# Packed attention, reordered first experts and a rebuilt expert-choice tail in a two-layer transformer kernel

## What was changed

The softmax attention becomes `attend_softmax`. Even heads lie in array rows 0 to 63 and odd heads in rows 64 to 127, seven constant rows of the stack mask later 32-blocks of keys, and 32 by 32 mask matmuls (`shade`) do the diagonal. Three pairs of PSUM banks are shared by scores and maxima, which run three units ahead; the maxima are taken 1024 wide. The Taylor attention becomes `attend_taylor`; its loads are as before. The first experts route two of eight chunks before the first expert and the rest later, and sum the down projection transposed. The norms use an integer seed and Newton steps on VectorE. In the tail, scores lie as 32 token blocks by expert on the partitions, the search counts 256 columns on each, indices come from one-hots of 16 and of 32 slots, each gathered row carries its scores, and there is one sum buffer. Most loops are written out. The core of the diff:

```diff
+def load_stacks(sp, b, stacks, scratch, done):
+    s, t0 = 2 * b % BUFS, T * (b % 2)
+    for name, st, sc in (("q", stacks[0], scratch[0]), ("k", stacks[1], scratch[1])):
+        src = sc[b // 2, :, :, :].rearrange("s (d h) t -> (s d) h t", h=H)
+        for m in range(2):
+            for s0, part, n in RUNS0[name]:
+                r0 = 64 * m + HD * s0
+                sp.dma_start(st[r0:r0 + HD * n, s:s + 2, :, :].rearrange("p s i t -> p (s i) t"),
+                             src[HD * part:HD * (part + n), m:H:2, t0:t0 + T]).then_inc(done, 16)
...
+def attend_softmax(nc, io, stacks, scratch, v_all, xn, norm, consts, wo, bo):
...
+                def fill(u, f):
...
+                    if f < 2:
+                        for i in range(2):
+                            for m in range(2):
+                                nc.tensor.matmul(bank(p, m)[:, T * i:T * i + T], qst[rows(m, fill_rows), s, 2 * f + i, P:2 * P],
+                                                 kst[rows(m, fill_rows), s, 2 * f + i, :], start=i == 0, stop=False,
+                                                 skip_group_check=True)
...
+                def shade(f):
+                    p, n, k0 = (1, 0, 2)[f], (2, 2, 4)[f], (P, P, 0)[f]
+                    for m in range(2):
+                        for b in range(4):
+                            here = slice(32 * b, 32 * b + 32)
+                            out = bank(p, m)[here, :].rearrange("p (h k) -> p h k", h=n)[:, :, k0 + 32 * b:k0 + 32 * b + 32]
+                            last = nc.tensor.matmul(out, ident_bf[:, here], tri4[:, 0:n, here], start=False, stop=True,
+                                                    skip_group_check=True)
+                    last.then_inc(s_af, 1)
...
+                for u in range(-LEAD, NU + 2):
+                    here, ahead, back = 0 <= u < NU, u + LEAD < NU, 0 <= u - 1 < NU
+                    b = (u - 3) // 2 if u % 2 == 1 and u >= 3 else None
+                    if here:
+                        scores(u, 0)
+                    if ahead:
+                        fill(u, 0)
+                    if here:
+                        scores(u, 1)
+                    if ahead:
+                        shade(0)
+                    if back:
+                        weighted(u - 1)
+                    if ahead:
+                        fill(u, 1)
+                        shade(1)
+                    if 0 <= u + 2 < NU:
+                        transpose_max(u + 2)
+                    if b is not None:
+                        transpose_att(b)
+                    if here:
+                        scores(u, 2)
+                    if ahead:
+                        fill(u, 2)
+                        shade(2)
+                    if back:
+                        turn_out(u - 1)
+                    if b is not None:
+                        project(b)
...
+                def reduce(w, f):
...
+                        nc.vector.reduce_max(mx[:, w % 2, :, 2 * f:2 * f + 2, 1:2],
+                                             pair[p][:, :].rearrange("p (m h k) -> p m h k", m=2, h=2), AX_X).then_inc(s_mx, 1)
...
 def expert_layer0(...):
-                    for t in range(4):
-                        last = nc.tensor.matmul(ps_d[:, t * P:(t + 1) * P], act[:, e % 2, t * P:(t + 1) * P], wdh[:, e, :],
-                                                start=False, stop=e == E - 1, skip_group_check=True)
+                    nc.tensor.matmul(ps_d[:, :], wd[:, e, :], act[:, n % 2, :], start=False, stop=e == E - 1,
+                                     skip_group_check=True).then_inc(s_dn, 1)
+                def turn_sums(c):
+                    pe.wait_ge(s_dc, c + 1)
+                    after(pe, s_wT, min(c + 2, NCH))
+                    for t in range(4):
+                        last = nc.tensor.transpose(ps_r[:, t * P:(t + 1) * P], dT[:, t * P:(t + 1) * P], ident[:, :])
+                    last.then_inc(s_dt, 1)
...
+def invert_root(nc, ve, sem, var, x, t, out):
...
+    step(nc.vector.tensor_scalar(x, var, EPS, None, ALU.add))
+    step(nc.vector.tensor_scalar(t.bitcast(I32), x.bitcast(I32), 1, None, ALU.logical_shift_right))
+    step(nc.vector.tensor_scalar(out.bitcast(I32), t.bitcast(I32), -1.0, float(RSQRT_SEED), ALU.mult, ALU.add))
+    for _ in range(3):
+        step(nc.vector.tensor_tensor(t, out, out, ALU.mult))
+        step(nc.vector.scalar_tensor_tensor(t, t, -0.5, x, ALU.mult, ALU.mult))
+        step(nc.vector.scalar_tensor_tensor(out, t, 1.5, out, ALU.add, ALU.mult))
...
 def choose_tokens(...):
+                        last = nc.tensor.matmul(ps_s[32 * g:32 * g + 32, 0:T], wgp[:, j, :], x3T[:, c % 2, T * i:T * i + T],
+                                                start=j == 0, stop=j == 3, skip_group_check=True)
...
-                        last = v.tensor_tensor(hit[:, j, :, :], score[:, :, :], wide(cand[:, j, :, :]), ALU.is_ge)
-                    bit(last)
-                    v.reduce_sum(count[:, :, :, :].rearrange("p j e o -> p (j e) o"),
-                                 hit[:, :, :, :].rearrange("p j e t -> p (j e) t"), AX_X).then_inc(s_cnt, 1)
+                    step(v.tensor_scalar(cand[:, :], table[:, 3 * r:3 * r + 3], thr[:, 0:1], None, ALU.add))
+                    for j in range(3):
+                        v.tensor_scalar(hit[:, j, :], score[:, :], cand[:, j:j + 1], 0.0, ALU.is_ge, ALU.add,
+                                        accum_out=count[:, j:j + 1]).then_inc(s_cnt, 1)
+                    ve.wait_ge(s_tot, r + 1)
+                    step(v.tensor_scalar(flag[:, :], ps_c[:, 0:3], CAP - 0.5, 0.0, ALU.is_ge, ALU.add, accum_out=reached[:, :]))
+                    step(v.scalar_tensor_tensor(thr[:, :], reached[:, :], 0.25 ** (r + 1), thr[:, :], ALU.mult, ALU.add))
...
+                for i in range(SLOTA):
+                    v.tensor_scalar(hot_a[:, :, i, :], high[:, :].rearrange("p (t e) -> p t e", e=E), float(SLOTB * i), row[:, 0:1], ALU.is_equal, ALU.mult).then_inc(s_hot, 1)
+                for i in range(SLOTB):
+                    v.tensor_scalar(hot_b[:, i, :], low[:, :], float(i), None, ALU.is_equal).then_inc(s_hot, 1)
...
 def expert_layer1(...):
+                def scatter(e):
+                    pool.wait_ge(s_ow, e + 1)
+                    after(pool, s_sc, 64 * e)
+                    for a in range(4):
+                        nc.gpsimd.indirect_dma_start(out=sum_d,
+                                                     out_offset=bass.IndirectOffsetOnAxis(ap=idx[:, a, e:e + 1], axis=0),
+                                                     in_=o[:, e % 2, a, :], in_offset=None, compute_op=ALU.add)\
+                            .then_inc(s_sc, 16)
...
+                sp.wait_ge(s_sc, 64 * E)
+                for i in range(4):
+                    sp.dma_start(xn[:, i * part:(i + 1) * part, :], src[:, i * part:(i + 1) * part, :]).then_inc(s_in[i], 16)
```

More of the change, by code:

```diff
@@ new lines, in _ @@
+                turn_score(6)
+                turn_weights(0)
+                turn_score(7)
+                for n in range(E * NCH):
+                    c, e = n // E, n % E
+                    if n >= 2:
+                        expand(n)
+                    broadcast(n)
+                    if n >= 2:
+                        reduce(n - 2)
+                    if e == 2 and c > 0:
+                        turn_sums(c - 1)
+                    if e == 5 and c + 1 < NCH:
+                        turn_weights(c + 1)
@@ new lines, in _ @@
+                normalise(0)
+                nc.vector.scalar_tensor_tensor(shift[:, :], stats[:, :, 0], -1.0, norm.rstd[:, :], ALU.mult, ALU.mult).then_inc(s_sh, 1)
+                normalise(1)
+                nc.vector.tensor_scalar(bup[:, :], bgu[:, :, 1], 1.0, None, ALU.add).then_inc(s_bup, 1)
+                normalise(2)
+                normalise(3)
+                keep_logits(0)
+                keep_logits(1)
+                pick_first(0)
+                normalise(4)
+                pick_second(0)
@@ new lines, in _ @@
+                normalise(5)
+                weigh_picks(0)
+                split_weights(0)
+                keep_logits(2)
+                keep_logits(3)
+                normalise(6)
+                normalise(7)
+                clip(0)
+                keep_logits(4)
+                keep_logits(5)
+                keep_logits(6)
+                keep_logits(7)
+                for n in range(1, E * NCH):
+                    c, e = n // E, n % E
+                    clip(n)
+                    weigh(n - 1)
+                    if n == 3:
+                        pick_first(1)
+                    if n == 5:
+                        pick_second(1)
+                    if n == 7:
+                        weigh_picks(1)
+                    if n == 9:
+                        split_weights(1)
+                    if e == 3 and c > 0:
+                        add_residual(c - 1)
+                    if e == 4 and c > 0:
```

(100 more changed lines are left out.)

2318 lines of the change are left out of this document (1167 added, 1151 removed).

## The computation

```python
# layer 0: causal softmax attention, 16 heads of 8, rotary q and k
att = softmax(where(causal, einsum('bhqd,bhkd->bhqk', q, k) * D ** -0.5, -inf))
x = layernorm(x + (att @ v) @ Wo + bo)
# layer 0: every token through 8 experts, weighted by the softmax of its two best router logits
gu = einsum('th,ehf->tef', x, gate_up_proj) + gate_up_proj_bias
act = (clip(up, -7, 7) + 1) * min(gate, 7) * sigmoid(1.702 * min(gate, 7))
x = layernorm(x + einsum('te,teh->th', w, einsum('tei,eih->teh', act, down_proj) + down_proj_bias))
# layer 1: causal linear attention, 16 heads, second order Taylor features of q and k (16 per head)
x = layernorm(x + (einsum(q, cumsum(k v)) / sum(q * cumsum(k))) @ Wo.T)
# layer 1: each of 8 experts picks its 512 best of 4096 tokens
scores = (tanh(x @ gate_w.T) + 1) * 0.5
vals, idx = top_k(scores.T, 512)
o = (gelu((layernorm(x[idx]) * gamma + beta) @ fc1 + b1) @ fc2 + b2) * vals
x = layernorm(x + x.at[idx].add(o))
```

## Where the time went without the edit

| What | us |
| --- | --- |
| median of 3 runs (lowest to highest) | 1186.62 (1181.77 to 1190.89) |
| span of the profiled execution | 1178.3 |
| TensorE busy | 864.4 (73%) |
| VectorE busy | 665.0 (56%) |
| ScalarE busy | 496.5 (42%) |
| GpSimd busy | 477.5 (41%) |

### One profiled run, no edit

How to read it: one execution, slowest core, us unless ns; L and a number is a source line. 1 busy time by engine, 2 the same in 40 slices (tenths; PEclk the granted TensorE clock), 3 DMA queues, 4 the chain that set the end, 5 groups by cost and what they waited for, 6 DMA issues and landing times. The chain is left out here.

```text
span 1178.3 us, 21249 instructions
## 1 busy us (share of the span) xinstructions
PE 864.4 (73%) x6405; PEld 501.1 (43%) x6436; DVE 665.0 (56%) x1624; ACT 496.5 (42%) x792; POOL 477.5 (41%) x558
## 2 busy tenths in 40 slices
PE   6749999999996899999977849999954120287710
PEld 3314455555555455555543325555644110255410
DVE  7844466666646677777776612333376779611114
ACT  2513355555552233333325747777723002721202
POOL 3822333443440145555433634444413500168731
PEclk9955699999996699999988979999965555588965
DMA  6553222222200000000003699999603500034444
GB/s 185 169 107 91 42 53 45 55 55 44 53 16 1 1 1 1 1 0 1 1 0 108 223 198 189 164 155 153 97 1 96 159 0 0 10 76 81 80 93 139
DMA packets 138482, 86.65 MB, mean 74 GB/s; under 512 B 12032, under 2 KB 134176, under 8 KB 138304
## 3 DMA queue, kind: packets, MB, share of 16 engines
q1 hardware_dynamic: 132800, 81.83, 31.3%
q0 software_dynamic: 5632, 4.20, 2.6%
HBM read 56.24 MB, written 29.36 MB: 73 GB/s over the span
## 5 line engine op out<-in xcount | busy, mean ns | idle before, releaser
L703 ACT ACTIVATE a_prob<-a_ps_b 128x1024 f32<-128x1024 f32 x192 | 196.9, 1026 | 136.3 <-PE a_ps_b L438 117.7
L741 POOL TENSOR_SCALAR_AFFINE_SELECT a_prob<-a_prob 128x512 f32<-128x512 f32 (+1 forms) x192 | 151.5, 789 | 251.2 <-ACT a_prob L703 251.1
L1119 POOL TENSOR_TENSOR m_prod<-m_upc,m_gate 128x512 f32<-128x512 f32 x64 | 103.3, 1614 | 106.3 <-DVE m_upc L1003 106.3
L582 DVE TENSOR_REDUCE a_mx<-a_ps_a 128x2 f32<-128x512 f32 x128 | 83.5, 687 | 72.5 <-PE a_ps_a L418 72.1
L1086 ACT ACTIVATE m_up<-m_ps_u,m_bup 128x512 f32<-128x512 f32 x64 | 43.9, 687 | 122.9 <-PE m_ps_u L883 122.9
L438 PE MATMUL a_ps_b<-qst,kst 51*128 51x256 bf16 (+1 forms) x512 | 82.2, 284 | 18.1 <-DMA kst<-scratch_k 16.6
L460 PE MATMUL a_ps_pv<-a_prob,a_v_now 128*32 128x256 f32 x1024 | 85.6, 407 | 12.9 <-ACT a_outT L683 10.8
L902 PE MATMUL m_ps_d<-m_wdh,m_act 128*128 128x128 f32 x512 | 75.8, 292 | 1.9 <-DVE m_act L1015 1.9
L1709 POOL DMA_INDIRECT m_y<-normed,m_idx x32 | 31.1, 972 | 103.5 <-DVE m_idx L1797 94.0
L902 PEld LDWEIGHTS m_ps_d<-m_wdh,m_act 128*128 128x128 f32 x512 | 63.4, 195 | 15.5 <-issue 12.4
L881 PE MATMUL m_ps_g<-m_x1T,wgu 128*128 128x512 f32 (+1 forms) x128 | 69.5, 626 | 0.0
(11 more groups left out here) (258 smaller groups left out, 1781.0 us busy)
## 6 DMA issues: line engine op xcount, KB each, us to landing
scratch_q<-p_parts SPq DMA_DIRECT2D x16, 384.0 KB, 2.6
scratch_k<-p_parts SPq DMA_DIRECT2D x16, 384.0 KB, 2.6
qst<-scratch_q SPq DMA_DIRECT2D x32, 192.0 KB, 3.4
kst<-scratch_k SPq DMA_DIRECT2D x32, 192.0 KB, 4.4
w<-in_w SPq DMA_DIRECT2D x8, 578.0 KB
qst<-scratch_q SPq DMA_DIRECT2D x64, 64.0 KB, 3.7
kst<-scratch_k SPq DMA_DIRECT2D x64, 64.0 KB, 4.4
qst<-scratch_q SPq DMA_DIRECT2D x32, 128.0 KB, 3.6
```

The source lines that it names most:

```text
L582: nc.vector.reduce_max(mx[:, s % 2, 2 * f:2 * f + 2, 1:2], ps_a[f % 2][:, :].rearrange("p (h k) -> p h k", h=2), AX_X).then_inc(s_mx, 1)
L703: nc.scalar.activation(prob[:, (3 * s + j) % 6, :], ps_b[(3 * s + j) % 2][:, :], ACT.Exp if softmax else ACT.Square, scale=scale, bias=0.0 ...
L741: nc.gpsimd.affine_select(out=blk, in_=blk, compare_op=ALU.is_ge, fill=0.0, base=0, pattern=[[0, n], [1, P]], channel_multiplier=-1).then_ ...
L1119: nc.gpsimd.tensor_tensor(prod[:, e % 2, :], upc[:, e % 2, :], gate[:, e % 2, :], ALU.mult).then_inc(s_pr, 1)
```

## Forecast, written ahead of the run

No single engine was taken to bound the kernel; each stage had its own limit. Savings of 67 (softmax attention), 30 (first experts), 12 (Taylor attention), 75 (scores to indices) and 33 (last experts) summed to 217, giving 970 us, range 900 to 1050.

## On the chip

Change in run time: -18.8%.

The changed kernel takes 954.79 us (median; 953.1 to 957.41) where the kernel before took 1188.76 us in the same comparison, a ratio of 0.8124 with an interval of 0.8039 to 0.821. The profiled execution after has a span of 951.3 us, against 1178.3 before.

| Stage, to its last instruction | before | after | change | predicted |
| --- | --- | --- | --- | --- |
| projection of layer 0, to the start of the last copy of v | 60.6 | 77.8 | +17.2 | none |
| softmax attention, to the last residual add | 297.8 | 188.1 | -109.7 | -67 |
| norm, routing, first experts, to the last `up` copy | 249.0 | 223.0 | -26.1 | -30 |
| last sums, norm, projection of layer 1, to the first square of the Taylor attention | 89.6 | 88.0 | -1.6 | none |
| Taylor attention, to the last residual add | 167.8 | 148.9 | -18.9 | -12 |

The account below looks back on a forecast made before the run.

Parts of the forecast that it names:

- the term for the softmax attention: Softmax attention: bound by TensorE, about 6.2 us a unit of eight heads, 230 us instead of 297, 67 saved.
- that for the last experts: Last experts: GpSimd's gathers and scatters remain, waiting on landings goes, one sum buffer halves the final load; about 33 us.
- what the forecast named: Taylor attention: stays bound by DMA, share 1.04, loads unchanged in number and size, so lighter TensorE work buys only 12 us.
- the chain of exponential, mask and weighted sum: Softmax attention: about 6.2 us a unit with this chain between about 5 us of TensorE and 4.9 us of VectorE.
- some cold time: Softmax attention: counted with start and drain, without its own number, in the 230 us forecast instead of 297.
- strongest way to a slower kernel: Softmax attention: no overlap, TensorE at half clock, units 12.7 us (134 more), tail gives only 105; 1215 us; slower 0.03.
- Scores to indices: Between Taylor attention and last experts: 157 us, VectorE and its round trips; search 25, slot search, scoring and norms, 75 saved.
- A search round: Threshold search: 256 columns on all partitions instead of 768 make 4.12 us 2.2, 25 us saved over 13 rounds.
- The first step: Last experts: waiting on landings goes, counted with the halved final load in about 33 us.
- the halved load: End of the last experts: one sum buffer halves the final load, counted with the vanished waits in about 33 us.
- The first experts: First experts: middle pure TensorE, 3.12 us an item; 10 from down matmul, 15 from routing, 5 from norm, 30 us saved.
- the merged norm: Ahead of the first experts: merging the norm saves 5 us of that stage's 30.

## Review

### Why the prediction was right on the total and wrong in its parts

The forecast was 970 us; the kernel took 954.79. The direction and the size are right, but the nearness of the total is luck: the term for the softmax attention was 43 us too small, that for the last experts 24 us too large, a loss of 17 us ahead of the attention was not foreseen, and the Taylor attention is not bound by what the forecast named.

**Main cause.** The kernel is 227 us shorter by the profiled spans, and 188 us of it come from two places. The softmax attention, from the last copy of v to its last residual add, fell from 297.8 to 188.1 us because TensorE, which bounds it, needs 4.88 us a unit in place of 7.56. The stretch from the Taylor attention to the first gather fell from 159.9 to 81.4 us because VectorE's search rounds and the building of the indices became shorter; with the old functions of the tail put back it took 158.2 us.

**The softmax attention: mechanism right, size too small.** The forecast said that TensorE bounds this stage and that two heads side by side in the array, 32-wide masks and fewer output transposes shorten it, to 6.2 us a unit of eight heads and by 67 us in all. It fell to 5.07 us a unit, from 7.94, and by 109.7 us. The failed step was the guess that the chain of exponential, mask and weighted sum would hold the unit at 6.2 us although TensorE needs only about 5. It doesn't: TensorE's busy time per unit went from 7.56 to 4.88 us, and the unit followed. Experiments show it. With both heads put back into the same array rows and nothing else changed, the unit was 5.85 us and the attention 27.4 us longer. With full-width masks alone it was 5.56 us and 15.1 us longer. With the same rows, the full masks and doubled output transposes it was 6.62 us and 51.9 us longer, with TensorE busy 85.00 of 85 us in the window of that run. So 51.9 of the 109.7 us are shown to be TensorE's work.

The other 58 us were not undone by a run. Of them 32 x 1.32 = 42 us lie in the steady units, 7.94 us before against 6.62 in that last run, and the traces say where. Added up from each matmul's start to the next, the matmuls for the maxima took 2.25 us a unit before and 1.55 in that run, the weighted sums 1.88 and 1.44, and all others 3.82 and 3.64. The first two are the same matmuls in the same number; what differs is the order and the waits. Before, two matmuls for the maxima (0.32 us) and one mask (0.22 us) alternated, 1.07 us for four heads with their masks; in that run four and then their masks take 0.86 us, and in the changed kernel about 0.5 us. The weighted sums came in three groups and now come together. Also, TensorE idled 0.4 us a unit before and not at all in that run. So order and waits make the 42 us by the traces; no run put the old order back.

**The start of the attention.** The rest, some 16 us, lies at the start and the drain. The granted clock of TensorE stayed at half (1.2 of 2.4 GHz) until between 137 and 138 us before, some 52 us behind the first exponential; now it is full between 106 and 107 us, some 10 us behind it. A unit took 12.7 us at half clock before, against 7.94 at full, so the later rise may make most of the 16 us; no run separates it. Windows of the kernel before, then of the one after, with the columns stretch, length, busy PE, PEld, DVE, ACT, POOL, clock, DMA share, GB/s:

```profile
126.00:132.00 6.00, 5.53 (x42) 3.10 (x42) 1.78 (x4) 3.18 (x6) 0.64 (x1) 0.50 0.01 3
132.00:138.00 6.00, 6.00 (x35) 2.92 (x33) 2.78 (x8) 1.28 (x3) 1.93 (x5) 0.53 0.34 65
138.00:144.00 6.00, 5.46 (x59) 2.83 (x59) 3.92 (x6) 2.93 (x5) 2.12 (x3) 1.00 0.11 32
```

```profile
97.00:103.00 6.00, 4.91 (x70) 2.10 (x69) 3.77 (x4) 3.98 (x5) 3.27 (x8) 0.50 0.81 170
103.00:109.00 6.00, 5.51 (x87) 2.82 (x84) 3.19 (x3) 2.87 (x5) 3.37 (x10) 0.70 0.26 57
109.00:115.00 6.00, 5.15 (x113) 2.82 (x115) 4.91 (x9) 4.88 (x7) 4.74 (x10) 1.00 0.39 112
```

The forecast counted "some cold time" without a number. Its strongest way to a slower kernel, a less busy TensorE that stays at half clock with no overlap in the array, did not come: the clock was 1.00 in the middle of the attention, with 81.77 of 85 us busy. Why the clock rose sooner stays open; TensorE had been busy 5.53 and 6.00 of 6 us before it rose in the one case and 4.91 in the other.

**A loss that was not foreseen.** The projection ahead of the attention is 17.2 us longer. The loads of the attention's first stacks were moved forward into it; SyncE issues those sixteen loads one after another from 34.39 to 46.8 us, and the next chunk's load comes out only at 46.84. ScalarE then waits 13.76 us for the rotated q and k of a chunk. With the stack loads put behind the last chunk, the projection ended 13.3 us sooner, but the attention only 4.6 us sooner and the kernel took 951.35 us: most of the loss is time that the attention would have spent waiting for its stacks. Both stages together gained 92.5 us.

**Scores to indices: right.** The forecast was 75 us for the stretch from the norm to the indices; it was 78.5. A search round takes 2.6 us instead of 4.3 (forecast 2.2 instead of 4.12, which was the shorter of two alternating lengths), and 13 of them 34.0 instead of 55.6, so they gave 21.5 (forecast 25). From the search to the first gather it takes 25.0 instead of 65.2 us (forecast 33 instead of 65), and the scores and norms ahead of the search gave 16.8 (forecast 18). With the old functions put back for the whole tail, this stretch was 76.8 us longer again.

**Last experts: wrong.** The forecast was 33 us, from two reasons: that waits on landings would go, and that one sum buffer in place of two halves the final load. It was 9.3 us. The first step failed because there was no such waiting in the steady period: one expert takes 12.63 us before and 12.64 after, made of four gathers of about 0.97 us, four scatters of about 1.57 us and eight issue gaps of 0.30 us, all on GpSimd. The forecast had itself said that GpSimd's issuing remains, and that left nothing to save but at the ends. The Trainium skill, "DMA: Bandwidth & Descriptors", section "SWDGE vs HWDGE vs iDMA", states that the descriptors of DMAs issued from GpSimd are computed in software there; the trace agrees so far that every gather and scatter holds GpSimd for 0.94 to 1.96 us. The one sum buffer even added waits: two late scatters stood 2.41 and 2.43 us until an earlier scatter into the buffer had landed, and first gather to last scatter became 3.6 us longer; with the old functions put back it was 3.7 us shorter again. At the end 12.9 us were won, about half of it (9.6 to 3.3 us) between the last scatter and the first load of the sum, and half (37.7 to 31.1 us) in loads, norm and store. So even the halved load was worth only a part of 6.6 us, since the norm and the store behind it remain.

**The first experts: right in sum.** Norm, routing and first experts gave 26.1 us of the 30 forecast. The forecast took 20 of them from routing ahead of the first expert and the merged norm, and 10 from the down matmul. The first expert's `up` copy comes 14.1 us behind the attention instead of 41.8, so 27.8 us are won ahead of it. Of that 7.8 us are lost again over the first ten of the 64 items, among which VectorE now routes the six later chunks, so 20.0 are left. The other 54 items took 6.1 us less. There an item takes 2.79 us instead of 3.12, but TensorE, busy 180 of 180 us before, is now busy 143.68 of 150: in each chunk of eight items it waits about 1.1 us for ScalarE's copy of the chunk's sums. No run undid a part of this.

**The Taylor attention: the bound was wrong.** It gave 18.9 us instead of 12. The forecast said that DMA bounds it, by a DMA share of 1.04, so that lighter TensorE work buys little. The traces show no such bound. The waits of the kernel before in this stage (697 to 865 us: engine, what it waited for, us in total, times, longest) read:

```profile
PE a_ps_pv L460 <- ACT a_outT L683: 10.6, 28, 0.6
PE a_ps_b L438 <- DMA kst<-scratch_k: 0.6, 1, 0.6
SPq L369 <- PE a_ps_b L442: 39.9, 22, 2.5
```

TensorE waited 0.6 us for a load, and SyncE held its loads back 39.9 us until TensorE was done with a buffer. TensorE was busy 73.90 of 80 us in the middle before and 96.59 of 100 after, that is, 4.70 us of a unit of 5.09 and 4.27 of one of 4.42. So the unit followed TensorE and its waits here too, and the loads followed the unit: their rate rose from 167 to 189 GB/s and the share from 1.04 to 1.15. No run undid a part of this stage.

The errors, +25.5 in the attention with the projection, +8.5 around the Taylor attention, +3.5 in the indices, -3.9 in the first experts and -23.7 in the last, leave 10 us: 217 forecast, 227 measured. That they cancel is luck.

### What to carry to other kernels

In a stage that TensorE bounds, add up TensorE's busy time per unit before and after, and take a longer chain behind it only if a row shows that chain waiting: here the unit followed TensorE from 7.94 down to 5.07 us. A DMA share near 1 is no bound by itself: look for an engine that waits for a load; in the Taylor attention before, TensorE waited 0.6 us for one. Where an engine's timeline shows only issue gaps between its own instructions, as GpSimd's 12.6 us an expert did, removing waits on other engines and on landings gains nothing there. A load moved forward takes its place in the issue queue, so look at which load then comes out later (17 us in the projection here), and at how much of that the next stage would have waited anyway (two thirds).

### What the runs showed of the hardware that was not expected

- Matmuls of two row groups of the array overlap whichever way they are issued, by turns or one group after the other: four of 256 columns took 0.23 us to the next group in both orders, and 0.45 us when all lay in the same rows.
- The granted clock can stay at half for long while TensorE looks busy: before, it was 0.50 from 100 to 132 us with 30.58 of 32 us busy. With the changed attention and both heads in the same rows it was still 0.50 from 103 to 109 us with 6.00 of 6 us busy.
- In the Taylor attention the rate of the same loads rose from 167 to 189 GB/s when the unit fell from 5.09 to 4.42 us, although the DMA share had already been 1.04.
